# A gated delta-rule block in chunks: the masked blocks' way to the solve, the place of the membrane recurrence, and the tiling of the state update

**Profiler page.** One profiled execution on the slowest core, in us unless ns is written; L12 is line 12 of the kernel. 1 busy time (PEld: TensorE's weight loads), 2 busy tenths in 40 slices (PEclk: granted clock), 3 DMA queues, 4 the chain that ended last, 5 costly groups with the idle time before them and its releaser, 6 DMA issues. The chain is left out here.

```text
span 2103.4 us, 46754 instructions
## 1 busy us (share of the span) xinstructions
PE 1451.9 (69%) x18252; PEld 905.4 (43%) x18280; DVE 1238.8 (59%) x2873; ACT 597.2 (28%) x1212; POOL 698.5 (33%) x1313
## 2 busy tenths in 40 slices
PE   1126587778778877787778867887688778665551
PEld 0003255335533553356335633563256436444551
DVE  1037555685667656865676567666765675344445
ACT  1014023422342234222432253225322522222221
POOL 3711723172316341633154325432542201100005
PEclk9557789799878998999789988998999889868995
DMA  2071100001000000100000000000100001112112
GB/s 66 5 284 37 35 7 7 14 15 26 13 7 21 19 20 7 21 19 20 7 21 19 20 7 21 19 20 7 21 19 20 2 21 27 46 63 79 35 32 81
DMA packets 110572, 64.74 MB, mean 31 GB/s; under 512 B 79874, under 2 KB 91330, under 8 KB 110355
## 3 DMA queue, kind: packets, MB, share of 16 engines
q1 hardware_dynamic: 99186, 38.52, 7.0%
q10 hardware_dynamic: 8448, 16.78, 2.2%
q0 software_dynamic: 2720, 6.36, 1.0%
HBM read 27.39 MB, written 34.24 MB: 29 GB/s over the span
## 5 line engine op out<-in xcount | busy, mean ns | idle before, releaser
L822 POOL COPY kx<-kend_t 32x256 f32<-32x256 f32 x256 | 122.5, 479 | 535.5 <-PE ps L1322 523.7
L1675 DVE SCALAR_TENSOR_TENSOR state<-state,gam,ps 128x128 f32<-128x128 f32 x512 | 137.5, 342 | 66.4 <-PE ps L1322 66.4
L1259 PE MATMUL ps<-wv,ident 128*128 128x512 f32 x320 | 167.2, 655 | 7.3 <-DVEq L1612 7.3
L1627 DVE TENSOR_TENSOR nv<-ps,nrm 128x512 f32<-128x512 f32 x64 | 44.2, 690 | 180.1 <-PE ps L1194 179.8
L748 POOL TENSOR_SCALAR residue<-mem 128x64 f32<-128x64 f32 x248 | 133.6, 539 | 21.7
L1605 DVE TENSOR_TENSOR tmp<-kq,kq_blk 128x31 f32<-128x31 f32 (+15 forms) x248 | 132.1, 533 | 11.5
L1496 DVE TENSOR_TENSOR kq_leaf<-kq,eleaf 128x1024 f32<-128x1024 f32 x32 | 39.4, 1232 | 157.0 <-ACT dleaf L939 112.3
L1322 PE MATMUL ps<-w,kx 128*64 128x128 f32 x2048 | 125.9, 276 | 0.0
L1322 PEld LDWEIGHTS ps<-w,kx 128*64 128x64 f32 x2048 | 110.5, 137 | 12.7 <-issue 12.7
L1117 PE MATMUL ps<-yt,headind 128*16 128x512 f32 x128 | 86.2, 811 | 40.3 <-ACT yt L912 28.8
L752 POOL TENSOR_TENSOR mem<-mem,residue 128x64 f32<-128x64 f32 x256 | 103.0, 402 | 20.0
(11 more groups left out here) (321 smaller groups left out, 3303.2 us busy)
## 6 DMA issues: line engine op xcount, KB each, us to landing
slot_d<-zeros ACTq DMA_DIRECT2D x16, 1024.0 KB, 13.2
a_d<-kq_pair SPq DMA_DIRECT2D x8, 512.0 KB, 2.7
kq_blk<-a_d SPq DMA_DIRECT2D x32, 128.0 KB, 3.5
u_d<-kq SPq DMA_DIRECT2D x8, 512.0 KB, 2.6
ub<-u_d SPq DMA_DIRECT2D x128, 32.0 KB, 1.9
wall<-in_w SPq DMA_DIRECT2D x8, 512.0 KB, 8.0
xin<-slot_d SPq DMA_DIRECT2D x39, 64.0 KB, 1.8
made_d<-ye SPq DMA_DIRECT2D x39, 64.0 KB, 1.5
```

The source lines that it names most:

```text
L822: m = pool.tensor_copy(kx[part, :, b4, :], kend_t[part, g, 2 * q:2 * q + 2, :])
L1259: pe.matmul(bw.t[:, :], ident[:, :], wv[:, 0:512], start=True, stop=True)
L1675: k = dve.scalar_tensor_tensor(out=state[:, hp, b, :], in0=state[:, hp, b, :], scalar=gam[:, hp, b:b + 1], in1=bd[j].t[:, DV * x:DV * x + ...
```

**Timings so far.**

- median of 3 runs: 2111.33 us (2104.64 to 2117.88)
- the profiled execution: 2105.1 us, span 2103.4 us
- TensorE busy: 1451.9 us (69%)
- VectorE busy: 1238.8 us (59%)
- ScalarE busy: 597.2 us (28%)
- GpSimd busy: 698.5 us (33%)

**Task.**

```python
h = silu(causal_conv4(rms(x) * w_norm_in))
q, k = normalized(h @ wq), normalized(h @ wk); v = h @ wv
sd = h @ w_spike; ab = silu(h @ w_au + b_au) @ w_ad + b_ad; bb = h @ w_beta + b_beta
def step(s, mem):                      # for each token t, each head
    mem = 0.9 * mem + sd_t             # membrane
    hard = mem > 0.5; mem = mem - hard * 0.5
    alpha = sigmoid(ab_t + alpha_spike * hard)
    beta = sigmoid(bb_t + sum(hard * beta_spike)) * any(hard)   # alpha = 1 where none is hard
    s = s * alpha
    s = s - beta * k_t (k_t . s) + beta * k_t v_t
    out = s . q_t
y = x + (rms(out) * w_hn) @ w_out * sigmoid(silu(x @ w_u1 + b_u1) @ w_u2 + b_u2)
y = y + (silu(h2 @ w_ff1) * (h2 @ w_ff3)) @ w_ff2               # h2 = rms(y) * w_ffn
x = layernorm(x + y)
x = layernorm(x + experts(x))          # top-1 of 8 experts
```

**Patch.** The blocks are computed transposed and stored pair by pair as soon as each pair is masked. They come back as `na`, are scaled there by one product with `cvt`, and the diagonal is written by a copy. The identity is no longer added and the 32x32 transposes of the blocks are gone. The solve's multiply reads `na[:, j, j+1:]` instead of `na[:, j+1:, j]`. The membrane recurrence is rewritten as 32 steps of two operations on VectorE, one behind each multiply and each subtraction of the solve; in the first chunk all 64 stand alone. Silu is one ScalarE operation in place of a tanh on ScalarE and a product on VectorE. The second layer norm's statistics are worked out from the first one's. ScalarE makes the factors of pair `p + 2` right after the transposed keys of pair `p`. The state update reads 32 rows of `kend_t` at a time instead of `kx`, which GpSimd filled. The read blocks go by DMA into `bb`, zero outside the diagonal blocks, so that the read takes one 128-row product for each head in place of four.

```diff
@@ the solve, VectorE
+            dve.tensor_tensor(na, na, cvt[:, :].unsqueeze(1).broadcast_to([P, CH, CH]), ALU.mult).then_inc(norm_step.sem, 1)
+            dve.tensor_copy(tu.rearrange("p i j -> p (i j)")[:, 0:CH * CH:CH + 1], cvt[:, :]).then_inc(norm_step.sem, 1)
...
+            if nxt:
+                driven(nxt)
             for j in range(CH - 1):
...
                 dve.tensor_tensor(prod, tu[:, 0:n, j:j + 1].broadcast_to([P, n, m]),
-                                  na[:, j + 1:CH, j].unsqueeze(1).broadcast_to([P, n, m]),
+                                  na[:, j, j + 1:CH].unsqueeze(1).broadcast_to([P, n, m]),
                                   ALU.mult).then_inc(tri_step, 1)
+                if rest:
+                    membrane(rest.pop(0))
                 dve.wait_ge(tri_step, 2 * j + 1)
                 i = dve.tensor_tensor(tu[:, 0:n, j + 1:CH], tu[:, 0:n, j + 1:CH], prod, ALU.subtract)
                 i.then_inc(tri_step if j < CH - 2 else tri_done.sem, 1)
+                if rest:
+                    membrane(rest.pop(0))
@@ new functions, VectorE (driven waits for the four drives in mem)
+        def driven(f):
+            for p in range(HP):
+                b = bank_of[f"sd{p}"]
+                dve.wait_ge(b.drained.sem, b.emptied(f, f"sd{p}"))
+        def membrane(n):
+            t = n // 2
+            now = mem[:, :, :, t].rearrange("p a b -> p (a b)")
+            last = carry[:, :] if t == 0 else mem[:, :, :, t - 1].rearrange("p a b -> p (a b)")
+            if n:
+                dve.wait_ge(rec_step, n)
+            if n % 2 == 0:
+                dve.scalar_tensor_tensor(out=residue[:, :], in0=last, scalar=THR2, in1=last,
+                                         op0=ALU.is_gt, op1=ALU.subtract).then_inc(rec_step, 1)
+            else:
+                dve.scalar_tensor_tensor(out=now, in0=residue[:, :], scalar=-DECAY, in1=now,
+                                         op0=ALU.mult, op1=ALU.add).then_inc(rec_step, 1)
@@ before the solve, VectorE
-            dve.tensor_tensor(a4, a4, eye[:, :].unsqueeze(1).unsqueeze(1).broadcast_to([P, HP, 8, CH]),
-                              ALU.add).then_inc(ab_ready.sem, 1)
...
-                i = dve.transpose(turned[:, 256 * p:256 * p + 256], ab[:, p, 0, :, :].rearrange("p u i -> p (u i)"))
...
-                i = dve.tensor_tensor(ca4[:, :, 2 * p:2 * p + 2, :],
...
+            dve.transpose(cvt[:, :], cvec[:, :]).then_inc(norm_step.sem, 1)
@@ the DMAs of the blocks, SyncE
-            sp_e.dma_start(a_d.rearrange("b i u j -> (b i) (u j)"), ca).then_inc(a_stored.sem, 16)
...
-            for b4 in range(GB):
-                sp_e.dma_start(na[CH * b4:CH * b4 + CH, :, :],
-                               a_d[b4].rearrange("i u j -> u i j")).then_inc(na_loaded.sem, 16)
+            for p in range(HP):
+                sp_e.wait_ge(ab_ready.sem, ab_ready.at(c, p + 1))
...
+                sp_e.dma_start(a_d[:, :, units, :].rearrange("b j u i -> (b j) u i"),
+                               ab[:, p, 0, :, :]).then_inc(a_stored.sem, 16)
...
+                for b4 in range(GB):
+                    for h2 in range(2):
+                        first = CH * b4 + 2 * p + h2
+                        sp_e.dma_start(na[first:CH * b4 + CH:H, :, :],
+                                       a_d[b4, :, 8 * p + h2:8 * p + 8:2, :].rearrange("j g i -> g j i")
+                                       ).then_inc(na_loaded.sem, 16)
+        def read_blocks(c, g):
+            for b4 in range(GB):
+                rows = slice(CH * b4, CH * b4 + CH)
+                for h2 in range(2):
+                    sp_e.dma_start(bb[rows, g % 2, h2:H:2, rows],
+                                   ab[rows, :, 1, 2 * g + h2, :]).then_inc(bb_loaded[g % 2].sem, 16)
@@ silu, ScalarE (one of three places)
-            act.activation(tz[:, :], cacc.rearrange("p b t -> p (b t)"), ACT.Tanh).then_inc(tz_ready.sem, 1)
+            act.activation(h[:, :], cacc.rearrange("p b t -> p (b t)"), ACT.Silu).then_inc(h_ready.sem, 1)
@@ the pair stage, ScalarE
             factors(c, 0)
             keys(c, 0)
+            factors(c, 1)
...
                     squares(c, p + 1)
-                    factors(c, p + 1)
...
+                if p + 2 < HP:
+                    factors(c, p + 2)
@@ the tile loop, TensorE: the read, then the state update
-                        for b4 in range(GB):
-                            part = slice(CH * b4, CH * b4 + CH)
-                            m = pe.matmul(by.t[part, cols], ab[part, hp, 1, 2 * g + h2, :], w[part, hq, :],
-                                          start=(hq == 0), stop=False)
+                        m = pe.matmul(by.t[:, cols], bb[:, g % 2, 4 * q + hq, :], w[:, hq, :], start=(hq == 0),
+                                      stop=False)
...
-                    for b4 in range(GB):
-                        for j in range(2):
-                            for h2 in range(2):
-                                o = DV * (2 * (b4 // 2) + j)
-                                m = pe.matmul(bd[b4 % 2].t[DK * h2:DK * h2 + DK, o:o + DV],
-                                              kx[:, j, b4, DK * h2:DK * h2 + DK], w[:, 2 * j + h2, :],
-                                              start=True, stop=True)
+                    for half in range(2):
+                        if half:
+                            m.then_inc(row_step, runs.next())
+                            pe.wait_ge(row_step, runs.n)
+                        for hq in range(4):
+                            for b4 in (2 * half, 2 * half + 1):
+                                part, rows = slice(CH * b4, CH * b4 + CH), slice(DK * (hq % 2), DK * (hq % 2) + DK)
+                                o = DV * (2 * half + hq // 2)
+                                m = pe.matmul(bd[b4 % 2].t[rows, o:o + DV], kend_t[part, g, 2 * q + hq // 2, rows],
+                                              w[part, hq, :], start=True, stop=True)
```

More of the change, by code:

```diff
@@ L209, in put @@
         other.rows, other.ranks = self.rows.on(rows), self.ranks.on(ranks)
-        other.x, other.zu, other.tu, other.gate, other.y1 = (room[n] for n in ("x", "zu", "tu", "gate", "y1"))
+        other.x, other.u, other.gate, other.y1 = (room[n] for n in ("x", "u", "gate", "y1"))
         other.sq, other.rs, other.h2, other.th = room["sq"], room["rs"], room["h2"], room["th"]
@@ L288, in head_on_scalar @@
     hd = w.hd
-    if stage == "tu":
-        act.wait_ge(w.a.drained.sem, w.a.emptied(c, "u1"))
-        act.activation(w.tu, w.zu, ACT.Tanh).then_inc(hd.tu_ready.sem, 1)
+    if stage == "u1":
+        act.wait_ge(w.a.full.sem, w.a.filled(c, "u1"))
+        act.activation(w.u, w.a.t[0:R, :], ACT.Silu, bias=hd.bu1[:, 0:1]).then_inc(w.a.drained.sem, 1)
     if stage == "gate":
@@ L324, in head_on_vector @@
     wide = lambda t: t.unsqueeze(2).broadcast_to([P, NG, E])
[L326 to L332, removed]
     if stage == "y1":
@@ L352, in head_on_vector @@
         dve.wait_ge(w.b.drained.sem, w.b.emptied(c, f"g{stage}"))
         dve.sem_inc(hd.hid_ready.sem, 1)
-    if stage in ("stat0", "stat1"):
-        n = ("stat0", "stat1").index(stage)
+    if stage == "stat":
         dve.wait_ge(w.rows.full.sem, w.rows.filled(c, "ff"))
         for g in range(NG):
-            i = dve.bn_stats(hd.st[:, g, :], w.xl[:, g, :] if n else w.rows.t[:, P * g:P * g + P])
+            i = dve.bn_stats(hd.st[:, g, :], w.rows.t[:, P * g:P * g + P])
         i.then_inc(hd.stat_step.sem, 1)
-        dve.wait_ge(hd.stat_step.sem, hd.stat_step.at(c, n + 1))
+        dve.wait_ge(hd.stat_step.sem, hd.stat_step.at(c, 1))
@@ L674, in body @@
                     sp_e.wait_ge(by.full.sem, by.filled(c, f"y{2 * (g - 2) + 1}"))
-                elif later(c):
-                    sp_e.wait_ge(by.full.sem, by.filled(c, f"y{TILES - 3 + 2 * g}", 1))
+                    read_blocks(c, g)
                 for b4 in range(GB):
-                    rows, cols = slice(CH * b4, CH * b4 + CH), slice(CH * b4, CH * b4 + CH)
-                    sp_e.dma_start(ub[rows, g % 2, :, cols],
+                    rows = slice(CH * b4, CH * b4 + CH)
+                    sp_e.dma_start(ub[rows, g % 2, :, rows],
                                    u_d[b4, g].rearrange("h c i -> c h i")).then_inc(ub_loaded[g % 2].sem, 16)
@@ L769, in body @@
                     pool.wait_ge(g_ready.sem, g_ready.at(c, 1))
-                    if later(c):
-                        pool.wait_ge(kx_ready.sem, kx_ready.at(c, TILES, 1))
                 if p >= 2 or later(c):
@@ L831, in _ @@
                                 None).then_inc(hd.scattered.sem, 16)
-        iterations(pool, first, body)
+        iterations(pool, load_x, body)
     @block.scalar
@@ L923, in turned @@
                 act.wait_ge(hd.gated.sem, hd.gated.at(last, 1))
+            elif g == 0 and not looped(c):
+                act.wait_ge(zeroed, 16 * ZFILL)
```

(55 more changed lines are left out.)

290 lines of the change are left out of this document (92 added, 198 removed).

**Estimate beforehand.** The chunk loop was taken as a chain passing from engine to engine, none busy over 69%. About 16 us a chunk, 112 over seven, and 30 once: 2111 - 142 = 1969 us; predicted 1970, range 1900 to 2045 us.

**After the run.** Change in run time: +0.51%.

| | before | after |
|---|---|---|
| median | 2117.83 us (33 runs) | 2124.68 us (33 runs) |
| profiled span | 2103.4 us | 2124.7 us |
| mean granted TensorE clock | 0.853 | 0.802 |

The ratio over all the runs is 1.0051, with a 95% interval of 1.0035 to 1.0068 (the two medians alone give 1.0032): the change made the kernel half a per cent slower, where 7% faster was forecast.

What follows compares the result with a forecast made beforehand.

Steps and rivals of the forecast that it cites:

- the pair stage: Pair stage: VectorE loses perhaps 6 of its 10.4 us wait for ScalarE's factors, as the next pair's are made first.
- the tile loop: Tile loop: row-tiled update 1.4 instead of 2.0 us, 5 us over eight tiles; smaller comparison and no GpSimd wait, 2 to 3.
- the blocks' way: From last mask to solve, 14.4 us: work shrinks to one pair's, but the solve awaits the next chunk's drives, so 4 saved.
- The solve: Contiguous multiply saves 5 us over 31 steps, silu and shorter second norm some 6; membrane steps cost perhaps 12 against that.
- the first chunk: First chunk: 64 membrane steps on VectorE, estimated 17 us, replace its 47.3 us wait for GpSimd; 30 us saved once.
- the way to a slower end: Membrane 34 us a chunk, longer solve lowers TensorE's tile-loop clock, small read-block loads delay it: 2140 us; slower by over 1%, 0.03.

**Why the prediction was wrong.**

**What cost the time.** Two side effects of the change on queues that take their work in order. First, ScalarE makes the next pair's factors earlier, and with that TensorE's next inputs later: the pair stage (from VectorE's first product of a chunk to the last mask) grew from 50.7 to 59.8 us a chunk, and with the old order alone put back it took 50.9 us and the kernel 2066 us in place of 2125 (0.976 of before). Second, the blocks are loaded by 32 DMAs a chunk, each of which holds SyncE's queue for 0.61 us, with a wait for a store between every eight: the last pair's store was issued 9.4 us after its mask, and VectorE waited 14.2 us for the blocks. With 4 loads behind all stores alone it waited 3.1 us, and the kernel took 2092 us (0.989 of before). With both mended it took 2002 us, 0.948 of before. Without these two side effects the change thus gains 5% where 7% was forecast. That this is near the forecast does not bear out its terms: even so, in a looped chunk, the pair stage saved 1 us of the 6 forecast and the tile loop lost 3 us where 5 or more were to be saved; only the blocks' way came out, at 4 us (7.3, less 3.0 in which the solve waited for the next chunk's drives). The solve made up for a part, with 6.6 us beside that wait for about 1, and so did the first chunk, whose solve gave 17 us that the forecast did not have. That much of the agreement is luck. A third loss, in the tile loop, stands below.

**The first chunk: 30 us to be saved, as VectorE would make the membrane itself and not wait 47 us for GpSimd.** Right in the mechanism. The 64 membrane steps took 19.8 us on VectorE and 24.9 us were saved. The forecast set 17 us for them; its row of 0.21 us gives 13, and it did not say where the rest came from. It left out that VectorE waited 19.5 us more for the membrane behind the first chunk's solve, where no other work stood: that wait is gone, and with it this solve took 29.7 us in place of 49.1.

**The solve: about even, as 12 us of membrane stand against 11 us of savings.** Better than that: 43.7 us in place of 50.3 in the looped chunks. The multiply, reading contiguously, fell from 533 to 343 ns, 5.9 us over 31 steps where 5 were forecast. VectorE's wait for GpSimd's membrane at the solve's end, 2.1 us in the mean, is gone, as forecast. The term that was mis-sized is the membrane: its steps cost between 4 and 5 us a chunk and not 12. Four operations of one step of the changed kernel's solve, by VectorE's timeline:

```profile
1099.68 0.38 DVE L1527 TENSOR_TENSOR tmp<-kq,nvr 128x220 f32<-128x220 f32 x1
1099.98 0.27 DVE L1353 SCALAR_TENSOR_TENSOR residue<-mem 128x64 f32<-128x64 f32 x1
1100.17 0.38 DVE L1533 TENSOR_TENSOR kq<-kq,tmp 128x220 f32<-128x220 f32 x1
1100.47 0.27 DVE L1356 SCALAR_TENSOR_TENSOR mem<-residue,mem 128x64 f32<-128x64 f32 x1
1100.65 0.37 DVE L1527 TENSOR_TENSOR tmp<-kq,nvr 128x207 f32<-128x207 f32 x1
```

The four last 1.30 us added up, and take 0.97 us from the first one's start to the next multiply's, because each starts before the one ahead has ended. The last chunk has no next membrane; there the same step of the same kernel has the two dependent operations alone and takes 0.84 us:

```profile
1733.12 0.39 DVE L1527 TENSOR_TENSOR tmp<-kq,nvr 128x220 f32<-128x220 f32 x1
1733.54 0.39 DVE L1533 TENSOR_TENSOR kq<-kq,tmp 128x220 f32<-128x220 f32 x1
1733.96 0.40 DVE L1527 TENSOR_TENSOR tmp<-kq,nvr 128x231 f32<-128x231 f32 x1
```

So the two membrane operations add 0.13 us to the step (0.10 to 0.14 at other sizes; 31 such steps, and the last two operations alone, give the 4 to 5 us), where two of them standing alone in the first chunk took 0.62. In the kernel before, whose multiply reads at a stride, the step took 1.01 us:

```profile
1083.79 0.55 DVE L1605 TENSOR_TENSOR tmp<-kq,kq_blk 128x220 f32<-128x220 f32 x1
1084.38 0.39 DVE L1609 TENSOR_TENSOR kq<-kq,tmp 128x220 f32<-128x220 f32 x1
1084.80 0.60 DVE L1605 TENSOR_TENSOR tmp<-kq,kq_blk 128x231 f32<-128x231 f32 x1
```

**The pair stage: 6 us to be saved, as VectorE waited 10.4 us for ScalarE's factors.** This step failed. It read the wait's last releaser as its cause, and asked neither what came next on the same path nor what the moved factors would hold up. TensorE's blocks, for which VectorE waits as well, were done only 3.6 us before the factors (1015.4 and 1018.9 us in the trace of before): no more than that could be gained. Moving 3.4 us of factors ahead of an eviction for which TensorE waits moved those blocks back: they were done 17.4 us after the stage's first product, in place of 12.7 before and 14.4 with the old order put back. So the wait that was to shrink changed its releaser and not its length: from the first pair to the second it took 16.9 us with the new order and 16.6 with the old one. The loss came in the next two intervals, 15.2 us for 9.4 and 16.9 for 14.0. There the factors stood ahead of ScalarE's square and root for the next chunk's norm: TensorE waited 4.6 us for the square in place of 1.3 and ran its next products at half clock (2.04 us for 1.10), and VectorE waited 3.0 us for the root. Against the kernel before it was 9.1 us a chunk the other way.

**From the last mask to the solve: 4 us to be saved, since only one pair's round trip is left.** This step failed. It counted trips, and not what the issues of 32 loads cost in one queue. The last pair's store could not be issued before the eight loads of the pair before it, 5.2 us, which themselves had stood behind eight others, and its own eight loads took 5.2 us more; the stage grew from 14.9 to 18.6 us. With 4 loads behind all stores alone it took 7.5 us, and the solve waited 3.3 us longer for the next chunk's drives: 4 us saved, so the forecast's sum was right without the queue. The Trainium skill, page "DMA: Bandwidth & Descriptors", section "Anatomy of one DMA", gives about 50 ns for the sequencer's dispatch of one DMA on GpSimd's path; an estimate from that alone is 0.4 us for eight. These loads go through SyncE, and the trace shows 0.61 us each and 5.2 us for eight, which decides for this case. The forecast named small loads as a part of the way to a slower end, but those of the read blocks (32 more DMAs a chunk), and with these and their product taken out the kernel took 1.0048 of before, with them 1.0051.

**The tile loop: 5 us by the row-tiled update, 2 to 3 by a smaller spike comparison and no wait for GpSimd.** This step failed by what it left out, the clock. The wait is counted with the solve above, and the comparison took 1.22 us in place of 2.28. The update's size was right, 1.42 us in place of 1.97, and most ways from tile to tile were 0.5 us shorter (7.3 us for 7.8, 8.4 for 8.9). The sum was wrong, +4.0 us: TensorE now arrives earlier at its wait for VectorE ahead of tile 6, pauses 2.02 us in place of 1.68, and runs the tile at half clock (1.2 instead of 2.4 GHz), 17.5 to 18.1 us to the next in place of 11.3 to 13.1. With the two other causes mended, the old products (the update's, and the read's, whose part in the loop was 0.3 us) brought the pause back to 1.68 us, the full clock with it, and the loop from 99.8 to 94.6 us (kernel 1971 us); two products with discarded results in the pause, with the row-tiled update kept, brought it to 95.7 us (1976 us). So in this loop the row-tiled update lost some 5 us a chunk where it should have won 5. The Trainium skill, page "TensorE: Matmul & The Clock Gate", section "What's actually happening", says "the default state is throttled, and activity releases the throttle"; this trace agrees: granted clock 0.53 in the window around tile 6, behind the 2.02 us pause, and 1.00 in tiles 1 and 2.

**Spread and range.** The range ended at 2045 us and the measured time lies 80 us above it; all the terms assumed that moved work meets an idle slot. A time within 1% of before, which is what came, was given a chance of 5%. The way to a slower end had the membrane's cost, the read blocks' loads and the clock as its causes. The clock did fall, from 0.853 to 0.802 in the mean, but after a pause in the tile loop and in a pair stage that waits more, not because of a longer solve, which was shorter.

**What stays open.** With each of the two main causes mended alone the kernel won 2.9 and 1.6 points, with both 5.7; the profiled runs put the rest into tile loops and pair stages, and none says why. The half clock at other places (from tile 2 to 3, 12.0 or 14.7 us in one and the same kernel) differs from chunk to chunk, and no run here says what decides it. The row-tiled update was tried only with the other two causes mended. Whether the length of the pause or the amount of work around it decides on the clock is open, since the products that filled the pause are both. That the blocks' loss comes from the number of loads, and not from the waits for single stores between them, is argued from 5.2 of 7.3 us and was not tried alone.

**What to carry to other kernels.**

A wait names what came last, not what it would take to shorten it. Before an operation is moved ahead on an engine that works in order, list what stands behind it and who waits for that, and read when the second-last of the wait's conditions was met: that is the limit of the gain. Here it was 3.6 us of a wait of 10.4. Count DMAs by their issues on the queue as well as by their bytes: splitting one transfer to start earlier can delay the last piece. A piece of work made faster on TensorE can lengthen its next wait and lose the clock there; look at the pause behind it.

**What the runs showed of the hardware that was not expected.**

A DMA of 16 KB and one of 128 KB held SyncE's queue about equally, 0.61 us (256 loads of the changed kernel) and 0.56 us (32 loads of the kernel with 4 a chunk, from 0.32 to 2.11 us; both medians), both in pieces of 128 bytes; the changed kernel's 128 KB stores held it 0.33 us. On VectorE a second chain of small operations laid between dependent ones was nearly free: 0.97 us for four operations where the same two dependent ones alone took 0.84, so 0.13 us for two operations that take 0.62 one after the other. On TensorE pauses of 2.02 to 2.13 us ahead of tile 6 were followed by half clock in the seven chunks of the changed kernel that have one, pauses of 1.68 to 1.79 us at the same place in the kernel before by full clock in all seven. In the pair stage two 128x512 products (of `xsq`) ran at half clock behind pauses of 4.59 us in all seven chunks, and at full clock behind 1.3 us in all seven with the old order.
